# Normalised rows split in row layout and turned by DMA; reductions, weight loads and bias additions at other places

## The chip, the cores and the metric

One Trainium2 chip, all 8 cores. The 16 batch entries are divided, two per core, and the cores exchange nothing. Each core has TensorE (PE, matrix products into PSUM banks), VectorE (DVE), ScalarE (ACT), GpSimd (POOL) and SyncE (SP), whose queue issues nearly all DMAs here. The metric is the device time of the slowest core in microseconds (us).

## What is computed

```python
def _L0_xattn_ref(pcd_up, pcd_down, Wq, Wk, Wv, Wskip):
    q = jnp.einsum('oc,bcn->bon', Wq, pcd_up)
    k = jnp.einsum('oc,bcm->bom', Wk, pcd_down)
    v = jnp.einsum('oc,bcm->bom', Wv, pcd_down)
    scale = jnp.sqrt(jnp.asarray(C, dtype=q.dtype))
    energy = jnp.einsum('bcn,bcm->bnm', q, k) / scale
    attention = jax.nn.softmax(energy, axis=-1)
    x = jnp.einsum('bnm,bcm->bcn', attention, v)
    skip = jnp.einsum('oc,bcn->bon', Wskip, pcd_up)
    return skip + x
...
    x = x + _L0_xattn_ref(_layernorm(x, axis=-1), ctx_1024, Wq, Wk, Wv, Wskip)
    x = x + _L0_ffn_ref(_layernorm(x, axis=-1), lora_A, lora_B, W, bias, lora_weights)
```

`x` is (16, 256, 2048), the context (16, 256, 512), `W` 2048 x 2048. The FFN is `x W^T + bias` plus a sum of eight LoRA terms of rank 16 (together rank 128). All is float32.

## The kernel before

A core holds its two batches b = 0, 1 in SBUF as `xb`, 128 partitions of rows, two row tiles t each, 2048 columns. Matrix products are made in float16: every operand is split into a high part and the low rest, and a product is three passes (`three_passes`, lines 1001 to 1003: high x high, high x low, low x high). ACT makes the high part (a copy into float16), DVE or POOL the low one (a subtraction). Operands are scaled by powers of two beforehand, found from their largest magnitude; a maximum over all partitions goes through PE by a small product with a constant (`whole_sum` line 1024, `columns_turned` line 1027).

**Attention** runs in eight steps s, four column blocks of 512 for each batch. In step s PE does `skip(s)` (12 matmuls), `energies(s+1)` (24), for s = 5, 6, 7 some transposes, then `reductions(s)` and `attention(s)` (24, two halves t). DVE does in step s: `normalise(s+2)`, the statistics of the block added in step s-1, four maxima of the energies s+1 (`negated_max`), the low halves of four probability tiles (`probability_lo`), and adds the two halves of attention s to `xb` (`attention_added`, line 774). ACT makes exponentials and high parts. SP turns each of the four split probability tiles by a DMA transpose (line 274), in order of issue; PE's attention waits for all four. Between them SP issues loads of the first weight quarter (1 MB a chunk, four chunks), and from step 5 on chunks of the second. POOL makes the low parts of the normalised input (line 561) and of the weights' first quarter (line 572, four operations each).

**Rows for the FFN.** After a batch's steps its rows are normalised again (line 793). PE turns them in groups of four 128 x 128 blocks (`rows_transposed`, line 1080; 8 groups a batch) into a PSUM bank; ACT takes the high part from the bank (line 438), DVE the low part (line 798), both into `yT`. The groups of batch 0 stand in steps 5 (two), 6 (two) and 7 (four); those of batch 1 between the matmuls of the FFN product (q = 0, rt = 1).

**FFN.** Four quarters q of 512 output columns, in each four row tiles rt of 16 x 3 matmuls (`ffn`). After rt = 2 of q = 0 PE computes `lora_down` for both batches (2 x 48 matmuls of 256 columns), which needs `a_split`; each later product has a `lora_up` among its matmuls, which needs `h_split` from `lora_lo` on DVE. POOL adds the bias to `xb` ahead of the results (`add_bias`, line 566; sixteen operations in all, four of them ahead of the low parts of LoRA A and B, twelve behind them). The bias arrives in `yn[0]`, when that is free.

What decides the order is the written order on each engine and the semaphores. Several buffers are used twice: `arena` holds keys, values, the turned probabilities of even steps, LoRA's raw matrices and later the odd weight quarters; `yT_store` holds early inputs, the turned probabilities of odd steps, then the turned rows.

Of the kernel before, what the change touches and what calls it, by code (L numbers as in the profile page):

```python
# [12 lines left out]
P = 128  # L13
# [22 lines left out]
def xattn_ffn(nc, x, ctx_, wq, wk, wvT, wskipT, lora_aT, lora_bT, lora_w, wT, bias, out):  # L36
# [10 lines left out]
    GK = NC // P  # L47
    GROUPS = CT * KT // GK
    assert B == 2 and CT == 2 and M == NC and STEPS == 4 and Q == 4 and lora_aT.shape[2] == P

    with ExitStack() as stack:
# [46 lines left out]
        yn_early = part(0, 2).bitcast(F32)  # L98
# [106 lines left out]
        yt_done, y_hi, y_lo = sem("yt_done"), sem("y_hi"), sem("y_lo")  # L205
# [10 lines left out]

        PER_TILE = KT // GK
        AT_STEP = {5: (0, 1), 6: (2, 3), 7: (4, 5, 6, 7)}
        GROUP_BANK = [[4, 5, 6, 7, 0, 1, 2, 3], [4, 5, 6, 7, 4, 5, 6, 7]]

        def y_part(b, g, q):
            t, k0 = g // PER_TILE, g % PER_TILE * GK
            return yT[b][:, q, k0:k0 + GK, t * P:(t + 1) * P]

        def group_bank(b, g):
            return bank[GROUP_BANK[b][g]]

# [10 lines left out]
        def _(sp):  # L238
# [75 lines left out]
        def _(act):  # L314
# [121 lines left out]
            def rows_hi(b, g):  # L436
                act.wait_ge(yt_done, GROUPS * b + g + 1)
                act.activation(y_part(b, g, 0), group_bank(b, g)[:, :].rearrange("p (k r) -> p k r", k=GK),
                               ACT.Copy).then_inc(y_hi, 1)
# [40 lines left out]
            for s in range(S):  # L480
# [3 lines left out]
                def rows():  # L484
                    for g in AT_STEP.get(s, ()):
                        rows_hi(0, g)
# [19 lines left out]
            for g in range(4):  # L506
                rows_hi(1, g)
            lora_a_scaled()
            for g in range(4, 6):
                rows_hi(1, g)  # L510
            lora_a_hi()
            for g in range(6, GROUPS):
                rows_hi(1, g)
            lora_b_hi()
            for q in range(1, Q):

                act.wait_ge(w_ready, q + 1)
                if q == 1:
                    act.wait_ge(att_done, CT * S)
                else:  # L520
                    act.wait_ge(ffn_done, RT * (q - 1))
                for c in range(WC):
                    weight_hi(q, c)
# [6 lines left out]
        def _(pool):  # L530
# [73 lines left out]
            for q in range(1, Q):  # L604
                for rt in range(RT):
                    add_bias(q, rt)
# [3 lines left out]
        def _(dve):  # L610
# [185 lines left out]
            def rows_lo(b, g):  # L796
                dve.wait_ge(y_hi, GROUPS * b + g + 1)
                dve.tensor_tensor(y_part(b, g, 1), group_bank(b, g)[:, :].rearrange("p (k r) -> p k r", k=GK),
                                  y_part(b, g, 0), ALU.subtract).then_inc(y_lo, 1)
# [94 lines left out]
            for s in range(S):  # L894
# [4 lines left out]
                if s == 3:  # L899
                    dve.wait_ge(w_sum, WC)  # L900
                    dve.tensor_reduce(w_rows, w_part, AX_X, ALU.max).then_inc(w_max, 1)
                if s == 4:
                    rows_stats(0)
                if s + 1 < S:
                    for t in range(NT):
                        negated_max(s + 1, t)
                if s == 1:
# [9 lines left out]
                if s + 1 < S:  # L917
                    inverse_sum(s + 1, 0, 1)
                    for g in AT_STEP.get(s, ()):
                        rows_lo(0, g)  # L920
                    probability_lo(s + 1, 0)
                    inverse_sum(s + 1, 2, 3)
                    probability_lo(s + 1, 1)
                if s == 0:
# [338 lines left out]
```

## Time and profile before

| | |
|---|---|
| time, median of 3 runs | 356.2 us (354.43 to 356.46) |
| the profiled execution | 357.39 us, of it 355.6 us span on the slowest core |
| spans of the eight cores | 340.6 to 355.6 us |
| mean granted clock, slowest core | 0.984 |
| PE busy | 327.6 us (92%) |
| DVE busy | 228.1 us (64%) |
| ACT busy | 134.0 us (38%) |
| POOL busy | 77.3 us (22%) |
| chain that ended last | PE 54%, DVE 24%, issue 7%, ACT 6%, POOL 4%, DMA 4% |

Busy shares are means over the whole span. Matmuls are pipelined, so that a row's duration (0.38 us) is longer than the distance to the next one. In rows of the timeline the bracket gives the idle time of the engine ahead of the instruction and what ended it; "x4" joins instructions that follow one another. PEclk is the granted clock, 1.00 being 2.4 GHz.

### The profile page before, as it was taken

The page shows a single profiled execution, that of the slowest core. Times are in us where ns is not written, and L with a number is a line of the kernel's source. Part 1 is how long each engine was busy: PE and PEld are TensorE (multiplying, and loading weights), DVE is VectorE, ACT ScalarE, POOL GpSimd, SP SyncE. Part 2 cuts the span into 40 slices and gives each one's busy share as a digit, 9 for nine tenths or more (in the row PEclk, how much of TensorE's full clock was granted, in tenths as well). Part 3 has the DMA queues.
Part 4 walks back from the last instruction along what each step waited for, and adds up shares of the span by engine and source line. Part 5 has one row for each costly group of instructions (what it writes and reads, how often), then busy time and mean ns, then how long its engine had stood idle before and what let it go on. Part 6 is the DMA issues. An engine that isn't in the chain of part 4 may idle for free.

```text
span 355.6 us, 4029 instructions; the slowest of 8 cores (340.6 to 355.6 us)
## 1 busy us (share of the span) xinstructions
PE 327.6 (92%) x1538; PEld 159.0 (45%) x1538; DVE 228.1 (64%) x378; ACT 134.0 (38%) x188; POOL 77.3 (22%) x73
## 2 busy tenths in 40 slices
PE   5998988987899999699999559999999999999995
PEld 2474433433444445245548324444444444444442
DVE  0098989888898998377968995905549255410101
ACT  1045983839858699502861400007100071000000
POOL 0021342060261732810499700000000000000000
PEclk9999999999999999899999969999999999999999
DMA  7990489415246367690300079001537001000000
GB/s 184 269 334 40 85 269 240 87 31 105 46 87 118 121 118 189 161 359 0 122 0 2 0 248 332 11 0 24 215 118 236 31 3 56 31 0 29 31 29 29
DMA packets 40851, 39.06 MB, mean 110 GB/s; under 512 B 34688, under 2 KB 34944, under 8 KB 38016
## 3 DMA queue, kind: packets, MB, share of 16 engines
q1 hardware_dynamic: 40688, 38.54, 38.1%
q10 hardware_dynamic: 144, 0.26, 0.4%
q8 instruction: 12, 0.20, 0.2%
q14 instruction: 7, 0.06, 0.0%
HBM read 26.21 MB, written 4.19 MB: 86 GB/s over the span
## 4 chain that ended last, share of the span: by engine, by line
PE 54%; DVE 24%; issue 7%; ACT 6%; POOL 4%; DMA 4%; SPq 1%; ACTq 0%; DVEq 0%; POOLq 0%
PE bank L1001 16%; PE bank L1003 16%; PE bank L1002 16%; DVE rowmax L746 4%; DVE xn L741 3%; PE bank L1010 3%; ACT prob L378 3%; DVE xb L774 2%; DVE w_split L648 2%; DVE stats L781 2%; PE bank L1017 2%; DMA yT_store<-in_wk 2%; DVE split_slot L648 2%; DVE nmax L756 1%; POOL xb L566 1%
## 5 line engine op out<-in xcount | busy, mean ns | idle before, releaser
L1001 PE MATMUL bank<-w_split,yT_store 128*128 128x512 f16 x128 | 48.9, 382 | 0.0
L1002 PE MATMUL bank<-w_split,yT_store 128*128 128x512 f16 x128 | 48.8, 381 | 0.0
L1003 PE MATMUL bank<-w_split,yT_store 128*128 128x512 f16 x128 | 48.8, 381 | 0.0
L1002 PE MATMUL bank<-arena,yT_store 128*128 128x512 f16 x128 | 48.5, 379 | 0.0
L1003 PE MATMUL bank<-arena,yT_store 128*128 128x512 f16 x128 | 48.5, 379 | 0.0
L1001 PE MATMUL bank<-arena,yT_store 128*128 128x512 f16 x128 | 48.5, 379 | 0.0
L1001 PE MATMUL bank<-arena 128*128 128x512 f16 x96 | 36.4, 379 | 3.6 <-DMA arena<-w_split 2.0
L648 DVE SCALAR_TENSOR_TENSOR arena<-w_raw,scalars,arena 128x2048 f16<-128x2048 f32 x8 | 33.1, 4143 | 6.7 <-POOL b_split L572 4.6
L1003 PE MATMUL bank<-arena 128*128 128x512 f16 x96 | 36.4, 379 | 0.0
L1002 PE MATMUL bank<-arena 128*128 128x512 f16 x96 | 36.4, 379 | 0.0
L846 DVE SCALAR_TENSOR_TENSOR xb<-bank,scalars,xb 128x512 f32<-128x512 f32 x16 | 12.0, 748 | 30.9 <-PE bank L1003 30.9
L433 ACT ACTIVATE arena<-w_raw,scalars 128x2048 f16<-128x2048 f32 x8 | 15.5, 1995 | 39.4 <-DVE scalars L810 39.4
L856 DVE SCALAR_TENSOR_TENSOR xb<-bank,scalars,xb 128x512 f32<-128x512 f32 x16 | 11.9, 749 | 27.0 <-PE bank L1003 26.9
L378 ACT ACTIVATE prob<-bank,nmax,scalars 128x512 f32<-128x512 f32 x32 | 24.8, 777 | 7.4 <-DVE nmax L756 7.4
L803 DVE TENSOR_REDUCE scalars<-w_raw 128x1 f32<-128x2048 f32 x12 | 27.4, 2282 | 0.2
L572 POOL TENSOR_TENSOR w_split<-w_raw,w_split 128x512 f16<-128x512 f32 x16 | 19.0, 1220 | 24.7 <-ACT w_split L430 24.7
L566 POOL TENSOR_TENSOR xb<-xb,yn 128x512 f32<-128x512 f32 x16 | 19.7, 1260 | 18.3 <-DMA yn<-in_bias 18.3
L433 ACT ACTIVATE w_split<-w_raw,scalars 128x2048 f16<-128x2048 f32 x4 | 7.7, 1994 | 40.7 <-DVE scalars L810 40.7
L561 POOL TENSOR_TENSOR arena<-xn,arena 128x512 f16<-128x512 f32 x14 | 16.1, 1171 | 29.0 <-ACT arena L372 29.0
L746 DVE TENSOR_REDUCE rowmax<-bank 128x1 f32<-128x512 f32 x32 | 21.8, 680 | 0.0
L1003 PEld LDWEIGHTS bank<-w_split,yT_store 128*128 128x128 f16 x128 | 12.6, 98 | 15.3 <-issue 0.5
L1001 PEld LDWEIGHTS bank<-arena,yT_store 128*128 128x128 f16 x128 | 12.6, 98 | 15.0
(155 smaller groups left out, 544.5 us busy)
## 6 DMA issues: line engine op xcount, KB each, us to landing
w_raw<-in_wT SPq DMA_DIRECT2D x16, 1024.0 KB, 6.3
out_x<-xb SPq DMA_DIRECT2D x16, 256.0 KB, 3.7
xb<-in_x SPq DMA_DIRECT2D x3, 1024.0 KB, 17.4
yT_store<-in_ctx SPq DMA_DIRECT2D x2, 512.0 KB, 8.2
arena<-in_lora_aT SPq DMA_DIRECT2D x1, 1024.0 KB, 9.4
arena<-in_lora_bT SPq DMA_DIRECT2D x1, 1024.0 KB, 11.4
yn<-in_bias SPq DMA_DIRECT2D x1, 1024.0 KB, 4.7
xb<-in_x SPq DMA_DIRECT2D x1, 512.0 KB, 15.1
```

Of the source, the lines that this page charges most:

```text
L378: act.activation(prob[:, t, :], ebank[t][:, :], ACT.Exp, bias=nmax[:, col(t)], scale=escale[s // STEPS], accum_out=rsum[:, col(t)]).then_i ...
L433: act.activation(w_part_of(q, c, 0), w_chunk(c), ACT.Copy, scale=w_sc[q % 2].scale).then_inc(w_hi, 1)
L561: pool.tensor_tensor(xn[:, s % 2, 1, t, :], xn32[:, t, :], xn[:, s % 2, 0, t, :], ALU.subtract).then_inc(xn_lo, 1)
L566: pool.tensor_tensor(chunk, chunk, bias_sb[:, cols(q)], ALU.add).then_inc(biased, 1)
L572: last = pool.tensor_tensor(lo[:, cols(i)], raw[:, cols(i)], hi[:, cols(i)], ALU.subtract)
L648: return dve.scalar_tensor_tensor(out=lo, in0=raw, scalar=scale, in1=hi, op0=ALU.mult, op1=ALU.subtract)
L746: dve.tensor_reduce(rowmax[:, col(t)], ebank[t][:, :], AX_X, ALU.max).then_inc(max_done, 1)
L803: chain(dve.tensor_reduce(w_part[:, c:c + 1], w_chunk(c), AX_X, ALU.max, apply_absolute_value=True))
L846: dve.scalar_tensor_tensor(out=chunk, in0=lora_bank[rt % 2][:, :], scalar=lora_scale, in1=chunk, op0=ALU.mult, op1=ALU.add).then_inc(lora_ ...
L1001: pe.matmul(dst, lhs[0], rhs[0], start=first, stop=False)
L1002: pe.matmul(dst, lhs[0], rhs[1], start=False, stop=False)
L1003: return pe.matmul(dst, lhs[1], rhs[0], start=False, stop=last)
```

## The change

- `rows_transposed` and its PSUM banks are gone, in both batches. A row tile is now split before it is turned: ACT writes the high part of the normalised rows in two halves of 1024 columns, DVE the low part, both into `arena` (`y_rows`), reading SBUF. SP then turns 4 blocks of 128 x 1024 for each tile by DMA (`rows_turned`, sixteen transposes in all). Tile 0 of batch 0 is split in step 5, tile 1 in step 6, both of batch 1 after step 7.
- The second normalisation of batch 0's rows is done one tile in step 4 and one in step 5 (before: both in step 4), both into `yn[0]`.
- `reductions(s)` on PE stands between the two halves of attention s, no longer ahead of both. On DVE `w_rows` of step 3 stands behind `probability_lo(4, 1)`, and what reads the reductions stands behind the first addition of attention.
- The statistics `second_stats(0)` stand at the end of step 0, and `probability_lo(1, 2)` and `(1, 3)` ahead of the first addition.
- Loads of the second weight quarter come one step later; the last one and the bias stand behind the sixteen transposes. The sum over LoRA's maxima is asked for in the middle of the product (0, 1) instead of behind its fourth tile.
- POOL's twelve later bias additions each wait for the FFN product one quarter ahead of theirs.

```diff
+            def rows_turned(b, t):
+                turned = yT_store[:, b].rearrange("p (f r) -> p f r", f=2 * KT)
+                blocks = 2 * N // P // 4
+                for i in range(4):
+                    if i % 2 == 0:
+                        sp.wait_ge(y_hi if i == 0 else y_lo, 2 * (CT * b + t + 1))
+                    sp.dma_start_transpose(turned[:, i * blocks:(i + 1) * blocks, t * P:(t + 1) * P],
+                                           y_rows(b, t)[:, i * blocks * P:(i + 1) * blocks * P]).then_inc(y_in[b][t], 16)
+
             for s in range(S):
                 probabilities_turned(s)
+                if s in (5, 6):
+                    rows_turned(0, s - 5)
...
-                if s >= 5:
-                    sp.wait_ge(w_lo, s - 4)
-                    load_w(1, s - 5)
+                if s >= 6:
+                    sp.wait_ge(w_lo, s - 5)
+                    load_w(1, s - 6)
...
+            sp.wait_ge(w_lo, 3)
+            load_w(1, 2)
+            sp.wait_ge(att_done, CT * S)
+            rows_turned(1, 0)
+            rows_turned(1, 1)
             sp.wait_ge(w_lo, WC)
             load_w(1, WC - 1)
 
-            sp.wait_ge(yt_done, GROUPS + PER_TILE)
             sp.dma_start(bias_sb, bias.partition_broadcast(P)).then_inc(bias_in, 16)
...
+            def rows_hi(b, t):
+                if b or t:
+                    last = (0, 0) if t and not b else (0, 1)
+                    act.wait_ge(y_in[last[0]][last[1]], 64)
+                act.wait_ge(yn_done, CT * b + t + 1)
+                for i in range(2):
+                    half = slice(i * HALF, (i + 1) * HALF)
+                    act.activation(y_rows(b, t)[:, half], yn[b * t][:, half], ACT.Copy).then_inc(y_hi, 1)
...
             for q in range(1, Q):
                 for rt in range(RT):
+
+                    pool.wait_ge(ffn_done, RT * (q - 1) + rt + 1)
                     add_bias(q, rt)
...
+            def rows_lo(b, t):
+                for i in range(2):
+                    dve.wait_ge(y_hi, 2 * (CT * b + t) + i + 1)
+                    half = slice(i * HALF, (i + 1) * HALF)
+                    dve.tensor_tensor(y_rows(b, t)[:, N + i * HALF:N + (i + 1) * HALF], yn[b * t][:, half],
+                                      y_rows(b, t)[:, half], ALU.subtract).then_inc(y_lo, 1)
...
-                if s == 3:
-                    dve.wait_ge(w_sum, WC)
-                    dve.tensor_reduce(w_rows, w_part, AX_X, ALU.max).then_inc(w_max, 1)
...
+                if s + 1 < S:
+                    inverse_sum(s + 1, 0, 1)
+                    if s in (5, 6):
+                        rows_lo(0, s - 5)
+                    probability_lo(s + 1, 0)
+                    inverse_sum(s + 1, 2, 3)
+                    probability_lo(s + 1, 1)
+                if s == 3:
+                    dve.wait_ge(w_sum, WC)
+                    dve.tensor_reduce(w_rows, w_part, AX_X, ALU.max).then_inc(w_max, 1)
...
                 if s == 0:
                     second_maxima()
+                    second_stats(0)
...
-                if s == 4:
-                    rows_normalise(0, 0, yn[0])
-                    rows_normalise(0, 1, yn_early)
+                if s in (4, 5):
+                    rows_normalise(0, s - 4, yn[0])
             added_stats(S - 1)
...
                     mm.then_inc(att_done, 1)
+                    if t == 0:
+                        reductions(s)
...
-                for g in AT_STEP.get(s, ()):
-                    rows_into_bank(s, g)
-                reductions(s)
                 attention(s)
```

On PE, around the reduction of step 3. Before, it stands behind the last matmuls of energies 4 and ahead of all of attention 3:

```order
L1003 MATMUL bank<-arena 128x512
L1027 MATMUL bank<-ident,scalars 1x128 [waits w_max,x1_done]
L1001 MATMUL bank<-yT_store,arena 128x512 [waits pT_in3,pT_in2,v_lo,pT_in1,pT_in0]
L1002 MATMUL bank<-yT_store,arena 128x512
L1003 MATMUL bank<-yT_store,arena 128x512
```

Now it stands between attention 3's twelfth matmul and its thirteenth, ahead of skip 4, which has the wait for `diag_ok`:

```order
L1012 MATMUL bank<-yT_store,arena 128x512
L1036 MATMUL bank<-ident,scalars 1x128 [waits w_max,x1_done]
L1010 MATMUL bank<-yT_store,arena 128x512
L1011 MATMUL bank<-yT_store,arena 128x512
L1012 MATMUL bank<-yT_store,arena 128x512
```

PE passes through the same 24 matmuls, and its wait for `w_max` has moved twelve of them on. On DVE, where `w_max` comes from (`w_rows` in the column store `scalars`), before:

```order
L781 BN_STATS stats<-xb 128x6 [waits x1_done] x2
L901 TENSOR_REDUCE scalars<-scalars 128x1 [waits w_sum]
L746 TENSOR_REDUCE rowmax<-bank 128x1 [waits e_done]
L756 TENSOR_SCALAR nmax<-rowmax,scalars 128x1 [waits max_done]
```

and now, behind the maxima and the first two probability tiles:

```order
L657 SCALAR_TENSOR_TENSOR split_slot<-prob,rinv,split_slot 128x512 [waits prob_hi]
L924 TENSOR_REDUCE scalars<-scalars 128x1 [waits w_sum]
L783 SCALAR_TENSOR_TENSOR xb<-bank,scalars,xb 128x512 [waits att_done]
L657 SCALAR_TENSOR_TENSOR w_split<-prob,rinv,w_split 128x512 [waits prob_hi]
L691 TENSOR_REDUCE scalars<-bank 1x1 [waits summed]
L657 SCALAR_TENSOR_TENSOR w_split<-prob,rinv,w_split 128x512 [waits prob_hi]
```

The reduction moved behind fifteen instructions of its step, and what reads PE's answer (line 691) behind the first addition. In SP's queue, steps 6 and 7 before (`w_raw` is a weight load, `h_split`, `split_slot` and `yT_store` hold the split probabilities):

```order
L262 DMA w_raw<-in_wT 128x2048 [waits w_lo]
L274 DMA_TRANSPOSE arena<-h_split 128x8x128 [waits prob_lo,att_done]
L274 DMA_TRANSPOSE arena<-split_slot 128x8x128 [waits prob_lo]
L274 DMA_TRANSPOSE arena<-yT_store 128x8x128 [waits prob_lo] x2
L262 DMA w_raw<-in_wT 128x2048 [waits w_lo]
L274 DMA_TRANSPOSE yT_store<-h_split 128x8x128 [waits prob_lo,att_done]
```

and now, with the transposes of the rows (line 274 of the new kernel, out of `arena`) ahead of each:

```order
L274 DMA_TRANSPOSE yT_store<-arena 128x8x128 [waits y_hi]
L274 DMA_TRANSPOSE yT_store<-arena 128x8x128
L274 DMA_TRANSPOSE yT_store<-arena 128x8x128 [waits y_lo]
L274 DMA_TRANSPOSE yT_store<-arena 128x8x128
L265 DMA_TRANSPOSE arena<-h_split 128x8x128 [waits prob_lo,att_done]
L265 DMA_TRANSPOSE arena<-split_slot 128x8x128 [waits prob_lo]
L265 DMA_TRANSPOSE arena<-yT_store 128x8x128 [waits prob_lo] x2
```

Four transposes of rows came ahead of the four of probabilities 6, and the same four stand again ahead of those of step 7, with a weight load between.

## Rows read from the trace of the kernel before

**Rows 1.** Timeline of PE: start us, duration us, engine, line, operation, tiles [idle before]

```profile
46.90 0.38 PE L1001 MATMUL bank<-arena 128*128 128x512 f16 x1 [0.89 <-DMA arena<-w_split]
...
89.83 0.38 PE L1027 MATMUL bank<-ident,scalars 128*1 128x128 f32 x2 [3.39 <-DVE scalars L901]
90.28 0.38 PE L1001 MATMUL bank<-yT_store,arena 128*128 128x512 f16 x1
...
145.18 0.38 PE L1001 MATMUL bank<-yT_store,arena 128*128 128x512 f16 x1 [3.24 <-DMA yT_store<-yT_store]
...
152.04 0.38 PE L1001 MATMUL bank<-w_split,yT_store 128*128 128x512 f16 x1
...
208.28 0.61 PE L1001 MATMUL bank<-b_split,h_split 128*128 128x512 f16 x1 [7.51 <-DVE h_split L648]
```

**Rows 2.** Stretches: us, busy us (count) of PE PEld DVE ACT POOL, clock, DMA share, GB/s

```profile
128.00:130.00 2.00, 2.00 (x11) 0.88 (x9) 2.00 (x5) 1.97 (x2) 0.00 (x0) 1.00 1.01 187
146.00:149.60 3.60, 3.60 (x10) 1.31 (x9) 0.04 (x1) 1.12 (x1) 2.40 (x3) 0.53 0.45 134
149.60:152.00 2.40, 2.40 (x12) 1.07 (x11) 0.71 (x1) 0.00 (x0) 2.09 (x2) 1.00 0.96 352
208.30:211.00 2.70, 2.70 (x7) 1.01 (x8) 2.70 (x2) 0.00 (x0) 0.00 (x0) 0.50 0.92 300
240.00:285.00 45.00, 45.00 (x212) 20.57 (x210) 24.72 (x21) 7.69 (x4) 0.00 (x0) 1.00 0.37 123
```

**Rows 3.** Instructions of DVE lines 648, 741, 798: duration ns min/median/max

```profile
L648 DVE SCALAR_TENSOR_TENSOR arena<-w_raw,scalars,arena x4: 2337/2338/16749, 187.9 to 211.1; 128x2048 f16<-128x2048 f32 x4
...
L741 DVE TENSOR_SCALAR xn<-xb,mv,rstd x14: 537/544/1382, 29.8 to 116.3; 128x512 f32<-128x512 f32 x14
...
L798 DVE TENSOR_TENSOR yT_store<-bank,yT_store x16: 679/681/692, 122.5 to 178.2; 128x512 f16<-128x512 f32 x16
```

**Rows 4.** Timeline of POOL

```profile
119.80 2.27 POOL L561 TENSOR_TENSOR arena<-xn,arena 128x512 f16<-128x512 f32 x2
...
178.83 4.50 POOL L572 TENSOR_TENSOR a_split<-arena,a_split 128x512 f16<-128x512 f32 x4
...
187.76 14.72 POOL L566 TENSOR_TENSOR xb<-xb,yn 128x512 f32<-128x512 f32 x12
```

**Rows 5.** Timeline of the SP queue

```profile
137.09 3.32 SPq L274 DMA_TRANSPOSE yT_store<-split_slot  x1
140.45 2.63 SPq L274 DMA_TRANSPOSE yT_store<-yT_store  x2
```

**Rows 6.** The chain of waits, in order of time: start us, us, what

```profile
112.60 1.25 DVE yn L793
...
163.21 0.44 PE bank L1080 x4
...
169.01 4.74 DMA yn<-in_bias
```

**Rows 7.** Timeline of DVE

```profile
49.59 2.47 DVE L689 BATCH_NORM_STATS2 stats<-xb 128x6 f32<-128x512 f32 x4
...
89.54 0.14 DVE L901 TENSOR_REDUCE scalars<-scalars 128x1 f32<-128x4 f32 x1
...
96.40 0.74 DVE L774 SCALAR_TENSOR_TENSOR xb<-bank,scalars,xb 128x512 f32<-128x512 f32 x1
...
105.15 0.68 DVE L746 TENSOR_REDUCE rowmax<-bank 128x1 f32<-128x512 f32 x1
...
121.35 0.68 DVE L746 TENSOR_REDUCE rowmax<-bank 128x1 f32<-128x512 f32 x1
```

**Rows 8.** Timeline of ACT, 1024 columns

```profile
98.00 1.06 ACT L365 ACTIVATE arena<-yT_store 128x1024 f16<-128x1024 f32 x1
```

**Rows 9.** DMA issues: tiles, queue, count, KB each, median us to landing

```profile
arena<-in_lora_aT SPq DMA_DIRECT2D x1, 1024.0 KB, 9.4
...
arena<-w_split SPq DMA_TRANSPOSE x6, 3.2
```

More of the change, by code:

```diff
@@ L97, in xattn_ffn @@
         yn = [sb("yn", [P, N], F32)[:, :], prob[:, :, :].rearrange("p t m -> p (t m)")]
-        yn_early = part(0, 2).bitcast(F32)
+        HALF = N // 2
         k0_raw = prob[:, 0:CT, :]
@@ L204, in xattn_ffn @@
         yn_done, biased = sem("yn_done"), sem("biased")
-        yt_done, y_hi, y_lo = sem("yt_done"), sem("y_hi"), sem("y_lo")
+        y_hi, y_lo = sem("y_hi"), sem("y_lo")
+        y_in = [[sem(f"y_in{b}{t}") for t in range(CT)] for b in range(B)]
         h_done, h_hi, h_lo = sem("h_done"), sem("h_hi"), sem("h_lo")
@@ L214, in xattn_ffn, with y_rows @@
         X0_LOADS = ((0, 0, 4), (1, 0, 2), (1, 2, 3), (1, 3, 4))
[L217 to L226, printed above, removed]
+        def y_rows(b, t):
+            return part(2, 2) if b and t else part(0, 2)
         def w_chunk(c):
@@ L906, in _ @@
                         negated_max(s + 1, t)
+                if s + 1 < S:
+                    inverse_sum(s + 1, 0, 1)
+                    if s in (5, 6):
+                        rows_lo(0, s - 5)
[5 more added lines that the diff above has]
+                    dve.tensor_reduce(w_rows, w_part, AX_X, ALU.max).then_inc(w_max, 1)
+                if s == 0:
+                    probability_lo(s + 1, 2)
+                    probability_lo(s + 1, 3)
+                attention_added(s, 0)
+                if 0 < s < S - 1:
+                    probability_lo(s + 1, 2)
                 if s == 1:
@@ L916, in _ @@
                     weight_scale(0, scratch(4)[:, 0:1])
[L917 to L924, printed above, removed]
-                    second_stats(0)
-                if s == S - 1:
-                    for g in AT_STEP[s]:
-                        rows_lo(0, g)
-                attention_added(s, 0)
-                if s + 1 < S:
-                    probability_lo(s + 1, 2)
+                if 0 < s < S - 1:
                     probability_lo(s + 1, 3)
@@ L948, in _ @@
             dve.tensor_scalar(coef[:, 1:2], coef[:, 0:1], LORA_SCALE, None, ALU.mult).then_inc(coef_ok, 1)
-            dve.wait_ge(yt_done, GROUPS)
             rows_normalise(1, 0, yn[0])
             rows_normalise(1, 1, yn[1])
+            rows_lo(1, 0)
             lora_a_max()
+            rows_lo(1, 1)
             lora_b_max()
-            for g in range(GROUPS):
-                rows_lo(1, g)
-                if g == 1:
-                    dve.wait_ge(ab_all, 1)
-                    lora_scales(bank[1][:, 0:2])
-                if g % 2:
-                    weight_max(1, g // 2)
+            weight_max(1, 0)
+            dve.wait_ge(ab_all, 1)
+            lora_scales(bank[1][:, 0:2])
+            for c in range(1, WC):
+                weight_max(1, c)
             add_result(0, 0)
@@ L1112, in ffn @@
                     pe.wait_ge(result, n - RT + 1)
+                else:
+                    pe.wait_ge(y_in[b][t], 64)
                 for k in range(KT):
```

60 lines of the change are left out of this document (11 added, 49 removed).

## The prediction

> **What bounds the kernel now.** I read four views: the engine's own waits, the timelines, the stretches, and the instructions of one line.
>
> Each core does eight attention steps (s = 0 to 7) and then the feed-forward part (FFN), which starts when TensorE (PE) reaches the first weight tile at 152.04 [rows 1]. From there PE is the limit. It multiplies without a gap to the end (45.00 us busy of 45 in a later stretch), except for one wait of 7.51 us for DVE at 208.28, followed by 2.7 us at half clock (0.50, the 1.2 GHz level) [rows 1, 2]. That wait has a long history. `weight_lo(1,0)` on DVE took 16.749 us where its twins take 2.338 [rows 3], while POOL ran twelve bias additions in 14.72 us, from 187.76 [rows 4]. The small `lora_lo`, which PE needed, stood behind it.
>
> Ahead of the FFN three things run nearly level. DVE is the chain. PE is full too: from attention 3 at 90.28 to its wait before attention 7 at 145.18 (3.24 us) [rows 1]. SP ends it: it issues a transpose every 1.3 us, with the 16 DMA engines at 1.01 of their time meanwhile [rows 2, 5], so transposes hardly overlap.
>
> **The change part by part.** I sum against this execution: 355.6 us span, 357.39 with what lies around it. The median of the runs is 356.2, and I put the difference on that.
>
> *Gains in the FFN.* Eight groups of transposes leave PE: 8 x 0.44 = 3.5 [rows 6]. The 7.5 wait goes. The half-clock stretch behind it: 2.7 us at 0.50 did 1.4 us of work, so 1.4. Sum 12.4. The new `ffn_done` waits on POOL hold back additions 4 to 12 of the twelve; they cost nothing, since each is used one quarter later and DVE is busy 24.7 of 45 us there [rows 2].
>
> *Step 0.* DVE adds attention 0 before, not after, four statistics (2.47 us). Attention 0 starts on PE at 46.90 [rows 1]; its 24 matmuls of 0.215 (212 in 45 us [rows 2] give 0.212) end at 52.1. DVE's statistics began at 49.59 [rows 7]; now two subtractions and one addition (2.0) stand there, so it is at the second addition at 51.6 and waits until 52.2: **+0.6**.
>
> *Step 3.* Behind the moved wait on PE stand the second half of attention 3, skip 4 and energies 5, and DVE waits for the last. PE now needs `w_max` between the halves of attention 3. First half: 90.7 to 93.3 (half of 5.2). DVE gives `w_max` only behind `probability_lo(4,1)`: before, `attention_added` stood there at 96.40 [rows 7]; plus 0.6, less the diagonal (0.2) no longer ahead of it, plus the reduction itself and its release, 0.3 (89.54 on DVE to 89.83 on PE): 97.1. After the small product the matmuls resume 0.45 later (89.83 to 90.28 [rows 1]), at 97.6. Before, they ran at 92.9. PE is **4.7 late**, and it had no slack of its own.
>
> *Step 4.* Energies 5 end at 108.0. DVE reads the last of them at 105.15 in the trace [rows 7], now 108.15: DVE **+3.0**; `attention_added(4,1)` ends 115.6. `w_ready` slips to 114.4, for this and because it now stands behind the probabilities and an addition. PE has its reduction and skip 5 by 116.1, energies 6 by 121.3.
>
> *Step 5.* One row normalisation (1.25 [rows 6]) moved on from step 4, and `normalise(7)` no longer meets POOL (two of about 0.5 for two of 1.38 [rows 3]): DVE catches up; its last maximum of energies 6 is at 121.5 (121.35 before) [rows 7]. Then the rows. ACT splits 2048 columns where it split 1024: two of 1.0 (1.06 for 1024 [rows 8]) against about 1.1 in all. DVE subtracts 2 x 1.2 (estimate: half of the 2.338 for 2048 from SBUF [rows 3]) against 2 x 0.68. Worse is the source. From PSUM this subtraction took 0.68 with POOL busy beside it (its maximum is 0.692) [rows 3]; from SBUF with two inputs it is of the kind that starved for 16.7. POOL's weight difference 0 follows `w_ready`: ACT 114.4 to 118.3, POOL four operations of 4.5, then `normalised_lo(7)` 2.27 [rows 4], to 125.1. So `rows_lo` runs 125.1 to 127.5, four subtractions and two additions of 0.66 and two small waits end step 5 at 131.8, and the other normalisation brings it to 133.1.
> SP turns the rows first and probabilities 6 behind them: 127.5 + 2.6 + 5.2 issues + 1.9 landing (3.2 less the 1.3 of the issue [rows 9]) = 137.2, which is when attention 6 can start; PE is ready for it at 134.3 (121.3 + 5.2 + 2.6 + 5.2).
>
> The rows show two ways of meeting POOL: `weight_lo`, with two inputs from SBUF, took 16.749 beside twelve POOL instructions, so it waited for the whole series; `normalise`, with one, took at most 1.382 for 0.54, so it waited for less than one POOL instruction (1.14) [rows 3, 4]. `rows_lo` has two inputs from SBUF, and I take the series. The Trainium skill, page "SBUF — State Buffer", section "SBUF: two separate sides", states that a DVE operation with two SBUF inputs and a GpSimd operation hold the shared ports for one whole instruction each while the other blocks, and that PSUM-fed ones stay out of it. By that this change moves the subtraction to the wrong side, and the trace agrees (0.692 at most from PSUM); that it can be shut out for twelve instructions, the row shows and the rule does not make so long: by the rule alone `rows_lo` would start 1.2 earlier and the sum be 1.2 lower.
>
> *Steps 6, 7.* Statistics (1.2) and the first two maxima (0.85 each) put `exponential(7,1)`'s end at 136.8; ACT's split ends 138.75. SP: four row transposes of 1.3 to 144.0 (the last two wait for DVE a little), weight load 0.4, first probability transpose 1.3; the second took 3.32 right behind a weight load [rows 5]; two more 2.6; landing 1.9: 153.6. Attention 7 took 6.86 (145.18 to 152.04), 3.6 us of it at clock 0.53 [rows 1, 2]: the FFN starts at about 160.5, **+8.5**.
>
> *New wait for the bias.* POOL needs the bias (4 additions, a third of 14.72: 4.9) before the difference of lora A (4.50) [rows 4]. SP issued it at 169.01; now behind eight row transposes and a weight load. With FFN start T: last addition 0.8, statistics 1.2 + 0.6, POOL 0.95, normalisation 1.26 bring the first rows at T + 4.8, ACT's split T + 6.7, eight transposes of 1.3 T + 17.1, load and issue T + 17.8. Landing alone 4.74, behind one load as `lora_aT` 9.4 [rows 6, 9]; I take 7.5 (4.7 plus 2.9 for 1 MB: 352 GB/s in the fullest stretch [rows 2]). T + 25.3 + 4.9 + 4.5 = T + 34.7. PE is at `lora_down` after three products of 10.4, T + 31.1: **+3.6**, between 0.8 and 5.5 by the two landings. Idle of this length cost 1.7 in attention 7 (6.86 for 5.2), after 3.24, and nothing after 3.39 at 89.83, where the matmuls ran on at full pace [rows 1]: 0 to 1.7, I take **+1.4**. `lora_lo` is then due 0.4 late, three additions (3.7) still starving `weight_lo(1,0)`: **+0.4**. Row tiles themselves arrive in time (T + 12 for T + 20.7). The second maximum for the weights is due at T + 26.1 for T + 26.5: nothing.
>
> Sum: -12.4 + 8.5 + 3.6 + 1.4 + 0.4 = +1.5. **357.7 us.**
>
> **The rivals.**
> *A, balance (0.42)*: the sum above, 353 to 360: what PE gains in the FFN is spent ahead of it and at the bias.
> *B, faster (0.28)*: PE's 4.7 in step 3 is absorbed and POOL does not starve the row subtraction, because DVE gets in between POOL's instructions as `normalise` did (a maximum of 1.38 [rows 3]). Then only SP's added transposes count: y_hi at 134.4 as before, FFN start 156, +3.9; the bias lands alone, +0.8. -12.4 + 4.7 = -7.7: 348.5. For it: `normalise` shows that DVE can get in. Against it: between 90.28 and attention 7 PE's rows show hardly any idle [rows 1].
> *C, slower (0.30)*: four loads (w twice, lora A, lora B) are issued at about 152 and the row transposes of batch 1 stand behind them in SP's queue. If they are still in flight at T + 6.7, each transpose can block as the second one did (+2.0 for one load). Two such blocks: bias +4, wait 7.6 instead of 3.6: 361.7. It decides if the bias lands later than T + 27.6. For it: the transpose of 3.32 [rows 5]. Against: 4 MB at 352 GB/s take 12 us, just done at 166 to 167.
> *D, POOL yields after one instruction (within A's 0.42)*: `rows_lo` waits as `normalise` did, so it starts by 123.9 in step 5 (-1.2), and `weight_lo(1,0)` is not starved by three additions (-0.4): 356.1, still in the balance. That is the case of the skill's rule on the page "SBUF — State Buffer". For it the row of 1.382, against it that of 16.749.
>
> **How the numbers follow.** Predicted is A. The middle is bounded by 1% (3.6 us), about what a measurement of this kernel can tell from no change. B's floor 348.5 has little beyond it, C's point is 361.7; the bounds of the unknown costs (bias 0.8 to 5.5, clock 0 to 1.7 at two waits) are inside. 350.5 to 362 leaves 1 in 10 on each side; A's own is 353 to 360. Faster 0.28, same 0.42, slower 0.30.
>
> **What would show it.** Step 3: a PE wait of near 4 us for the `w_max` reduction between two halves of attention 3. Step 5: `rows_lo` much longer than 1.2. FFN start near 160. PE wait for POOL's a_split before `lora_down`, none of 7.5 in the last product of the first quarter. FFN start near 156 would make B right; a bias landing after T + 28 C. The forecast is wrong if transposes overlap each other, or if PE catches up the 4.7 before step 6.

## The result and the profile after

The changed kernel takes 363.47 us (median of 4; 362.72 to 363.66) against 356.33 us (median of 4; 354.43 to 356.96) before: a ratio of 1.021 [1.017, 1.026]. It is slower, clear of the noise, and above the upper end of the range (362); whether by more than 2% the interval leaves open. In three of the comparisons below the chip ran some cores at a lower clock, whatever the kernel: there I read only cores above a granted clock of 0.95 ("the clocked cores"), or the time at which the FFN starts, and give no ratio.

The profiled execution took 363.32 us, with a span of 361.4 us on core 5, the core that was also the slowest before (355.6): +5.8 where the forecast said +1.5. From the page of the changed kernel, busy time by engine, and the chain that ended last:

```profile
PE 327.4 (91%) x1474; PEld 153.6 (43%) x1474; DVE 216.6 (60%) x370; ACT 133.6 (37%) x180; POOL 82.0 (23%) x73
...
PE 57%; DVE 20%; SPq 7%; DMA 6%; ACT 4%; POOL 3%; issue 3%; ACTq 0%; DVEq 0%; POOLq 0%
```

What PE waited for on core 5 (us in total, times, longest):

```profile
PE bank L1010 <- DMA yT_store<-yT_store: 7.8, 1, 7.8
PE bank L1010 <- POOL a_split L579: 4.6, 1, 4.6
PE bank L1010 <- DVE scalars L654: 3.9, 1, 3.9
PE bank L1036 <- DVE scalars L924: 3.1, 1, 3.1
PE bank L1010 <- DMA arena<-yT_store: 2.7, 1, 2.7
```

Three waits of [rows 1] were 3.39, 3.24 and 7.51. The last is gone; five stand here, and all five have their place in PE's timeline below, with the start of the FFN (162.98, in [rows 1] 152.04) and the end of the LoRA products (212.23):

```profile
69.23 0.61 PE L1010 MATMUL bank<-arena,wsk 128*128 128x512 f16 x1 [3.88 <-DVE scalars L654]
...
97.04 0.38 PE L1036 MATMUL bank<-ident,scalars 128*1 128x128 f32 x2 [3.09 <-DVE scalars L924]
...
101.59 0.43 PE L1010 MATMUL bank<-arena,wsk 128*128 128x512 f16 x1
...
138.55 0.38 PE L1010 MATMUL bank<-arena 128*128 128x512 f16 x1 [2.67 <-DMA arena<-yT_store]
...
155.97 0.58 PE L1010 MATMUL bank<-yT_store,arena 128*128 128x512 f16 x1 [7.80 <-DMA yT_store<-yT_store]
...
162.98 0.38 PE L1010 MATMUL bank<-w_split,yT_store 128*128 128x512 f16 x1
...
199.56 0.37 PE L1010 MATMUL bank<-yT_store,a_split 128*128 128x256 f16 x1 [4.59 <-POOL a_split L579]
...
212.23 0.38 PE L1010 MATMUL bank<-w_split,yT_store 128*128 128x512 f16 x1
```

The stretches behind each of these waits (us, busy us and count of PE, PEld, DVE, ACT, POOL, then clock, DMA share, GB/s). The clock was below full behind every one of the five:

```profile
69.00:72.00 3.00, 2.77 (x7) 1.03 (x8) 3.00 (x7) 2.97 (x3) 0.00 (x0) 0.50 0.83 159
96.00:100.00 4.00, 2.96 (x11) 1.21 (x12) 2.98 (x6) 3.36 (x5) 0.53 (x1) 0.78 1.19 123
138.50:142.00 3.50, 3.45 (x10) 1.34 (x11) 3.46 (x8) 3.50 (x8) 0.66 (x1) 0.60 0.34 66
156.00:159.50 3.50, 3.50 (x9) 1.25 (x10) 0.00 (x0) 0.00 (x0) 0.57 (x1) 0.50 0.88 260
200.00:208.00 8.00, 8.00 (x57) 6.32 (x56) 4.04 (x2) 0.39 (x1) 8.00 (x6) 0.75 0.01 2
```

DVE and POOL where they meet, first DVE's timeline, then POOL's. `rows_lo` in step 5 is the row at 124.15, beside POOL's `normalised_lo(7)` at 124.27; the weights and bias additions meet at 203.9:

```profile
122.97 0.69 DVE L755 TENSOR_REDUCE rowmax<-bank 128x1 f32<-128x512 f32 x1
...
124.15 3.34 DVE L809 TENSOR_TENSOR arena<-yn,arena 128x1024 f16<-128x1024 f32 x2
...
203.96 6.56 DVE L657 SCALAR_TENSOR_TENSOR arena<-w_raw,scalars,arena 128x2048 f16<-128x2048 f32 x2 [10.01 <-POOL b_split L579]
```

```profile
124.27 4.23 POOL L568 TENSOR_TENSOR arena<-xn,arena 128x512 f16<-128x512 f32 x2
...
190.03 4.94 POOL L573 TENSOR_TENSOR xb<-xb,yn 128x512 f32<-128x512 f32 x4 [23.52 <-DMA yn<-in_bias]
194.93 4.49 POOL L579 TENSOR_TENSOR a_split<-arena,a_split 128x512 f16<-128x512 f32 x4
...
203.83 7.82 POOL L573 TENSOR_TENSOR xb<-xb,yn 128x512 f32<-128x512 f32 x3
```

SP's queue: the turned rows (L274), the probabilities (L265), the bias (L301):

```profile
125.00 6.10 SPq L274 DMA_TRANSPOSE yT_store<-arena  x4
...
139.71 5.28 SPq L274 DMA_TRANSPOSE yT_store<-arena  x4
...
146.96 4.20 SPq L265 DMA_TRANSPOSE yT_store<-split_slot  x1
...
170.06 11.24 SPq L274 DMA_TRANSPOSE yT_store<-arena  x8
...
181.96 0.43 SPq L301 DMA_DIRECT2D yn<-in_bias  x1
```

**All eight cores, not one.** The prediction read core 5 of the kernel before. Its 16.749 us for `weight_lo(1,0)` [rows 3] is not what most cores show. The same line on core 0:

```profile
L648 DVE SCALAR_TENSOR_TENSOR arena<-w_raw,scalars,arena x4: 2695/3095/3351, 185.2 to 200.6; 128x2048 f16<-128x2048 f32 x4
```

and POOL's twelve additions on core 0, which took 14.72 on core 5 [rows 4]:

```profile
185.09 22.96 POOL L566 TENSOR_TENSOR xb<-xb,yn 128x512 f32<-128x512 f32 x12
```

Only cores 1, 5 and 6 had DVE shut out (16.7 us) and a PE wait of 7.5 to 7.7. On the other five DVE and POOL took turns, and PE waited for nothing behind the start of its FFN. With the start of the FFN on PE, and the rest of the span behind it (span less start):

| | FFN starts, cores 0 to 7, mean | from there to the end | mean span |
|---|---|---|---|
| before | 144.96 to 152.04, 148.9 | 194.5 to 194.6 on five cores, 203.6 to 204.9 on cores 1, 5, 6 | 347.0 |
| after | 156.93 to 162.98, 159.8 | 198.1 to 199.3 on all | 358.6 |

The FFN starts 10.9 us later. From there on, three cores gain 5 us and five lose 4. The mean core is 11.5 us longer; that the slowest is only 5.8 longer is because it had been a shut-out core.

### The profile page after: what moved, and what is told of

The parts are those of the page before. It is cut to its first block, busy times and chain, and to the rows that moved or that the text cites. A ratio compares the mean times of both kernels' runs of the same rounds, so it can differ in the third digit from the quotient of the medians.

```text
span 361.4 us, 3892 instructions; the slowest of 8 cores (356.2 to 361.4 us)
## 1 busy us (share of the span) xinstructions
PE 327.4 (91%) x1474; PEld 153.6 (43%) x1474; DVE 216.6 (60%) x370; ACT 133.6 (37%) x180; POOL 82.0 (23%) x73
## 4 chain that ended last, share of the span: by engine, by line
PE 57%; DVE 20%; SPq 7%; DMA 6%; ACT 4%; POOL 3%; issue 3%; ACTq 0%; DVEq 0%; POOLq 0%
PE bank L1010 17%; PE bank L1011 17%; PE bank L1012 17%; SPq L274 4%; DVE rowmax L755 3%; PE bank L1019 3%; SPq L265 2%; DMA yn<-in_bias 2%; DVE stats L790 2%; PE bank L1026 2%; DVE xb L783 2%; DMA yT_store<-in_wk 2%; DVE xn L750 1%; ACT prob L384 1%; POOL xb L573 1%
## 5 line engine op out<-in xcount | busy, mean ns | idle before, releaser
L573 POOL TENSOR_TENSOR xb<-xb,yn 128x512 f32<-128x512 f32 x16 | 24.2, 1522 | 115.5 <-PE bank L1012 92.0
L1010 PE MATMUL bank<-arena 128*128 128x512 f16 x96 | 37.6, 392 | 5.0 <-DMA arena<-yT_store 2.7
L1011 PE MATMUL bank<-arena 128*128 128x512 f16 x96 | 37.6, 392 | 0.0
L1012 PE MATMUL bank<-arena 128*128 128x512 f16 x96 | 37.4, 390 | 0.0
L657 DVE SCALAR_TENSOR_TENSOR arena<-w_raw,scalars,arena 128x2048 f16<-128x2048 f32 x8 | 21.3, 2676 | 13.5 <-POOL b_split L579 10.0
L857 DVE SCALAR_TENSOR_TENSOR xb<-bank,scalars,xb 128x512 f32<-128x512 f32 x16 | 12.0, 749 | 29.1 <-PE bank L1012 29.1
L867 DVE SCALAR_TENSOR_TENSOR xb<-bank,scalars,xb 128x512 f32<-128x512 f32 x16 | 12.0, 750 | 28.8 <-PE bank L1012 26.8
L568 POOL TENSOR_TENSOR arena<-xn,arena 128x512 f16<-128x512 f32 x14 | 18.1, 1310 | 29.8 <-ACT arena L378 29.8
L579 POOL TENSOR_TENSOR w_split<-w_raw,w_split 128x512 f16<-128x512 f32 x16 | 17.9, 1151 | 26.1 <-ACT w_split L436 26.1
L783 DVE SCALAR_TENSOR_TENSOR xb<-bank,scalars,xb 128x512 f32<-128x512 f32 x16 | 11.9, 746 | 18.5 <-PE bank L1012 18.5
L1010 PE MATMUL bank<-yT_store,arena 128*128 128x512 f16 x32 | 13.4, 417 | 9.1 <-DMA yT_store<-yT_store 7.8
```

The costliest lines, as they stand in the source:

```text
L568: pool.tensor_tensor(xn[:, s % 2, 1, t, :], xn32[:, t, :], xn[:, s % 2, 0, t, :], ALU.subtract).then_inc(xn_lo, 1)
L573: pool.tensor_tensor(chunk, chunk, bias_sb[:, cols(q)], ALU.add).then_inc(biased, 1)
L579: last = pool.tensor_tensor(lo[:, cols(i)], raw[:, cols(i)], hi[:, cols(i)], ALU.subtract)
L657: return dve.scalar_tensor_tensor(out=lo, in0=raw, scalar=scale, in1=hi, op0=ALU.mult, op1=ALU.subtract)
L783: dve.scalar_tensor_tensor(out=chunk, in0=abank[s % 2][t][:, :], scalar=oscale[b], in1=chunk, op0=ALU.mult, op1=ALU.add).then_inc(x1_done, 1)
L1010: pe.matmul(dst, lhs[0], rhs[0], start=first, stop=False)
```

## The experiments

### Is the long wait bound to this change? (e1, e5, e10; e2)

One line of the change alone, in the kernel before:

```diff
                 for rt in range(RT):
+                    pool.wait_ge(ffn_done, RT * (q - 1) + rt + 1)
                     add_bias(q, rt)
```

> The kernel before, with one thing of the change: each of POOL's twelve later bias additions waits for the FFN product one quarter ahead of its own. Theory (POOL's uninterrupted series of additions shuts out weight_lo(1,0) on DVE, which took 16.75 us there, and lora_lo stands behind it): PE's wait of 7.5 us at 208.3 and the 1.4 us lost at half clock behind it go, weight_lo(1,0) falls under 7 us, time 347.4 (356.3 - 8.9). Rival (three additions are still free to run at once and do most of the harm, or PE waited for the low parts of LoRA A and B): weight_lo(1,0) stays over 8 us and the time is 354 or more.

> The same kernel as e1 (before, with POOL's twelve later additions waiting for the FFN products), since e1's times are disturbed. In the kernel before, three of eight cores (1, 5, 6) have a weight_lo(1,0) of 16.7 us and PE's wait of 7.5 us behind it, on the other five POOL and DVE take turns and no wait is left; the slowest core was one of the three (355.6 us against 346.3 for the slowest of the others). Theory (whether DVE is shut out is decided anew on each core, and the waits cap it at three additions): no core over 6 us, time 348 to 350. Rival (the waits only trade one delay for another): within 2 us of the kernel before.

> The kernel before with GpSimd's bias additions of a query waiting for ffn_done, as e1 and e5, timed again since both were timed in disturbed calls. Theory: no core shows weight_lo shut out for twelve additions (no row above 6 us) nor PE's 7.5 us wait for lora_lo, and the slowest core's time is 346 to 348 us against 356 before, a ratio of 0.972 to 0.978. Rival: the slowest core's time is set by something else, and the ratio stays within 0.99 to 1.01.

In the profiles of all three none of the 24 cores shows a `weight_lo` above 5.74 us or a wait for `lora_lo`. e10 gives the time: **346.84 us against 356.55, ratio 0.976 [0.971, 0.980]**, and e5's profiled execution took 346.31. In e10's six runs no core took more than 347.1 us; in the eleven of the kernel before the slowest core took 350.7 to 355.2. On core 5, the line of [rows 3]:

```profile
L649 DVE SCALAR_TENSOR_TENSOR arena<-w_raw,scalars,arena x4: 2339/2346/5730, 186.2 to 201.1; 128x2048 f16<-128x2048 f32 x4
```

Six of the eight cores are still shut out, but for the three additions that POOL may now run in a row and no longer for twelve. The core at 5.73 shows POOL at its own pace, 3.70 for three; the core of the next fence takes turns, 7.82 for three. From POOL's timeline in e10, core 5:

```profile
186.03 3.70 POOL L566 TENSOR_TENSOR xb<-xb,yn 128x512 f32<-128x512 f32 x3
208.87 1.27 POOL L566 TENSOR_TENSOR xb<-xb,yn 128x512 f32<-128x512 f32 x1 [19.14 <-PE bank L1004]
```

and core 0:

```profile
185.79 7.82 POOL L566 TENSOR_TENSOR xb<-xb,yn 128x512 f32<-128x512 f32 x3
```

Every core takes 194.5 to 194.7 from the FFN's start to its end. The reverse, the waits out of the changed kernel:

```diff
                 for rt in range(RT):
-                    pool.wait_ge(ffn_done, RT * (q - 1) + rt + 1)
                     add_bias(q, rt)
```

> The changed kernel without the waits of POOL's bias additions for the FFN products. Theory (a series of POOL additions without waits between them shuts DVE out for all of its 14.7 us): weight_lo(1,0) takes 17 us, lora_lo comes at about 224.6 where PE needs it at 215.5, a wait of 9 us and 1.4 us of half clock behind it, time 374. Rival (DVE and POOL take turns one instruction at a time, as the 6.56 us of two weight_lo beside three additions in 7.82 us look in the changed kernel): each weight_lo takes at most 3.6 us, no wait for lora_lo, 363.5.

Cores 5 and 6 were shut out again, and the other six took turns. From the FFN's start to its end the clocked cores 0, 1 and 4 took 198.2 to 199.2, as in the changed kernel, and core 5 took 208.9 (span 371.3 at a clock of 0.949):

```profile
L656 DVE SCALAR_TENSOR_TENSOR arena<-w_raw,scalars,arena x4: 2335/2338/16729, 202.9 to 226.1; 128x2048 f16<-128x2048 f32 x4
...
  PE bank L1009: 8.4, 1
```

The wait of 8.4 is near the theory's 9; its time of 374 could not be tested. So the long wait hangs on POOL's twelve additions in a row, in either kernel, and one line removes it. That line gives 9.7 us on the slowest core, and 4.0 on the mean of the eight (347.0 to 343.0), since most cores had no such wait. The changed kernel has it too, and is 363.47 - 346.84 = 16.6 us above e10: this is what the rest of the change costs.

### Small sums late (e3, e7, e12; e11)

e3 moves one reduction back to where it stood:

```diff
                 if s:
                     added_stats(s - 1)
+                if s == 3:
+                    dve.wait_ge(w_sum, WC)
+                    dve.tensor_reduce(w_rows, w_part, AX_X, ALU.max).then_inc(w_max, 1)
...
-                if s == 3:
-                    dve.wait_ge(w_sum, WC)
-                    dve.tensor_reduce(w_rows, w_part, AX_X, ALU.max).then_inc(w_max, 1)
                 if s == 0:
```

> The changed kernel with the reduction of w_rows in step 3 back ahead of the maxima on DVE; PE's own reduction stays between the halves of attention 3. Theory (PE's wait of 3.1 us in step 3, and the matmuls at half clock behind it, are passed on through energies 5 to all that follows): no wait there, FFN start 4 us earlier than 163.0, time 359.5. Rival (SP's queue of transposes sets the FFN's start, and what is ahead of it is slack): energies 5 come earlier, the FFN starts within 1 us of 163.0, 363.5.

The 3.1 us wait went, and the FFN started at 155.8 on the mean, 4.0 earlier. The clocked cores 6 and 7 took 357.5 and 352.0. e7 and e12 (one kernel) also put the scales of stage 1, the diagonal and the weight scale back ahead of the probabilities:

```diff
+                if s == 1:
+                    dve.wait_ge(summed, 1)
+                    keys_scale(1, scratch(1)[:, 0:1])
+                    values_scale(1, scratch(1)[:, 1:2])
...
                 if s + 1 < S:
                     inverse_sum(s + 1, 0, 1)
```

> The changed kernel with the small sums as in the kernel before: on DVE w_rows ahead of the maxima, the scales and the diagonal ahead of the inverse sums, on PE each reduction ahead of both halves of attention. Theory (of the moved sums only that of step 3 is passed on, as e3's eight FFN starts, 4.0 us earlier in the mean, show): FFN start 4 us earlier, time 359.5. Rival (PE's wait of 3.9 us for v_scaled in step 2 and the half clock behind it are passed on as well): FFN start 6 us or more earlier than 159.8 in the mean, 357.5 or less.

> e7 again, which was timed in a disturbed call: the changed kernel with the sums, scales, diagonal and the reduction over w_part where they stood before. Theory: 5 us off the changed kernel's 363.5, so 357.5 to 359.5 for the slowest core, a ratio to before of 1.003 to 1.008. Rival: 3 us of it at most is seen (the later waits for a_lo and for the turned rows take the rest), 360.5 or more.

In e7 the clocked cores 0 to 3 start the FFN at 155.1, 5.1 earlier than the same cores of the changed kernel, and end 4.9 earlier (354.0). e12 took 368.35 us with no core above a clock of 0.94; its FFN starts at 157.3, only 2.5 earlier, and how much of that the clock took is open. The wait of 3.9 for `v_scaled` was thus worth about 1 at most, less than the cores of one execution differ. Then the late sums alone, in the kernel before (with e10's line), the edits of e7 reversed:

```diff
-                if s == 1:
-                    dve.wait_ge(summed, 1)
...
                 attention_added(s, 0)
                 if s + 1 < S:
                     probability_lo(s + 1, 2)
+                if s == 1:
+                    dve.wait_ge(summed, 1)
...
                     mm.then_inc(att_done, 1)
+                    if t == 0:
+                        reductions(s)
...
-                reductions(s)
```

> One part of the change alone, in the kernel before: the small sums, scales, diagonal and the last reduction over w_part are placed where the change has them (behind the first probability_lo and attention_added), and GpSimd's bias additions wait for ffn_done as in e10, so that no core can be shut out. TensorE still transposes the rows. Theory, from e7 (undisturbed cores 4.9 us shorter with the sums placed as before): PE waits about 4 us for v_scaled in stage 2 and 3 us for w_max in stage 3, the FFN starts about 5 us later than in e10 (148.4 on the mean), and the slowest core's time is 351 to 353 against 346.8 for e10. Rival: the stages absorb both waits, since the energies' maxima arrive late anyway, and the time stays within 1 us of e10.

My theory fell. With the sums late, the FFN starts at 150.1 on the mean, 1.7 later than in e10, not 5, and that at a lower clock (0.93 to 0.957). On core 3 PE's waits are

```profile
PE bank L1029 <- DVE scalars L914: 3.2, 1, 3.2
...
PE bank L1003 <- DMA yT_store<-yT_store: 0.4, 1, 0.4
```

where e10 waited 2.2 to 4.1 for the turned probabilities (`yT_store<-yT_store`): the late sums were taken out of that wait. In the changed kernel that wait is 7.7 to 9.4, yet it did not absorb them; a likely reason, which no run separates, is that the rows and transposes ahead of it move with DVE. The same placement costs 1.7 in one kernel and up to 5 in the other.

### Rows ahead of the probabilities, bias behind the rows (e4, e6)

```diff
                 probabilities_turned(s)
-                if s in (5, 6):
-                    rows_turned(0, s - 5)
+                if s in (6, 7):
+                    rows_turned(0, s - 6)
```

> The changed kernel with SP's four row transposes of each tile of batch 0 issued behind the probabilities of the next step (6 and 7) and not ahead of them. Theory (attention 6 and 7 wait because SP issues one transpose per 1.3 us and the four of the rows stand first): the waits of 2.67 us before attention 6 and 7.8 us before attention 7 shrink by 5.3 us together or more, FFN start near 157, time 357.5. Rival (the transposes only change places: ScalarE's split of the second tile waits for the first tile's transposes to release the buffer, or the FFN waits for its rows): gain under 1.5 us, 362 or more.

The FFN starts at 157.1, 2.7 earlier; the theory had counted 5.3 or more. PE's wait before attention 6 fell from 2.7 to 0.8 on core 5, but the one before attention 7 grew from 7.8 to 8.8. The rows share one buffer, and ACT now waited for it. From ACT's timeline, core 5:

```profile
136.38 2.01 ACT L449 ACTIVATE arena<-yn 128x1024 f16<-128x1024 f32 x2 [3.90 <-DMA yT_store<-arena]
```

The four clocked cores end at 357.5 on the mean, only 1.1 earlier than the changed kernel: behind the FFN's start PE now waits 1.6 to 4.1 for the second weight maximum, and still 2.9 to 4.6 for `a_split`.

e6 issues the bias between the two tiles of batch 1:

```diff
             rows_turned(1, 0)
+            sp.dma_start(bias_sb, bias.partition_broadcast(P)).then_inc(bias_in, 16)
             rows_turned(1, 1)
...
-            sp.dma_start(bias_sb, bias.partition_broadcast(P)).then_inc(bias_in, 16)
```

> The changed kernel with the bias DMA issued between the row transposes of tile (1,0) and those of (1,1), ahead of the last weight load. Theory (PE's 4.6 us wait for the low part of LoRA A and the half clock behind it come from the bias standing behind eight transposes and a load): both go, FFN shorter by 6 us, time 357.5. Rival (the bias, 1 MB into SBUF, holds up the last transposes and the weight load behind them, and PE waits for the maximum of the weights instead): PE's wait for w_max grows from 0.2 to 3 us or more, gain under 3 us, 360.5 or more.

The wait for `a_split` is gone on all cores. In its place PE waits 2.3 to 4.2 for the second weight maximum, whose last load still stands behind the transposes. The profiled execution took 359.84 us. Spans are 350.9 to 358.0, on the mean 354.1, 4.5 below the changed kernel: between theory and rival.

### All placements together (e8, e9)

e8 is e7 with e4, e6 and `a_split` as a second buffer for the rows (the waits that go with it are not shown):

```diff
-            return part(2, 2) if b and t else part(0, 2)
+            if t:
+                return part(2, 2) if b else a_split[:, :, :].rearrange("p q n -> p (q n)")
+            return part(0, 2)
```

e9 moves the last load as well:

```diff
             load_w(1, 2)
+            sp.wait_ge(w_lo, WC)
+            load_w(1, WC - 1)
             sp.wait_ge(att_done, CT * S)
```

> The changed kernel with the sums as in e7, the bias as in e6, and the row transposes of batch 0 behind the next step's probabilities as in e4, the second tile split into a_split (still free then) so that ScalarE doesn't wait for the first tile's transposes (3.9 us in e4). Theory (the three places are all that the change loses, and the missing transposes on PE are a gain of 3.5 us): mean FFN start near 150, no PE wait above 1.5 us behind it, time 346 to 349, no slower than e5. Rival (sixteen more transposes keep the 16 DMA engines busy 21 us in the stretch where weights and probabilities need them, so the FFN cannot start as early as before whatever their place): mean FFN start 153 or more, time over 351, slower than e5.

> The changed kernel with the small sums, scales and bias placed as in e8, and the last load of FFN weights (w_raw of part 1) issued ahead of the turned rows of query stage 1 instead of behind them. Theory: in e8 the last reduction over w_part waited 4.3 to 5.4 us on PE because that load stood behind the bias and the transposes; ahead of them it lands in time, that wait and its half clock go (about 6 us), and the undisturbed cores' spans fall from 348.5 to 342 to 344, level with e5 (341.6): what the change saves on TensorE (3.5 us of transposes) is then given back by the rows' way over DMA. Rival: the load and the transposes collide, attention 7 waits longer for its rows, and the mean stays at 347 or more.

e8: FFN at 149.7, as expected; its clocked cores took 345.9 to 352.0 (mean 348.5), with PE waiting 4.3 to 5.4 for the weight maximum, where the theory had no wait above 1.5. e9: that wait is gone, FFN at 150.2, **350.08 us, ratio to before 0.985 [0.981, 0.988]**. From the view of the cores:

```profile
core 3: 348.3 us, clock 0.976
core 4: 340.5 us, clock 0.985
```

Their PE waits, core 3 first, then core 4:

```profile
PE bank L1009 <- POOL a_split L579: 2.7, 1, 2.7
```

```profile
PE bank L1009 <- POOL a_split L579: 0.6, 1, 0.6
```

Core 4 goes from the FFN's start to its end in 340.5 - 148.6 = 191.9, against 194.5 in e10, so taking the transposes from TensorE does give 2.6 us or more there (3.5 had been counted). Over the cores the part is 191.9 to 197.6, mean 194.6: the wait for `a_split`, behind the bias, is 0.6 to 3.8 and eats the gain again, and the start is 1.8 later than e10's 148.4. The mean span, 344.8, is above the theory's 342 to 344 and above e10's 343.0. The rival (347 or more) fell. On the slowest core the way over DMA is still 3.2 us behind e10 (350.08 against 346.84), with all these placements.

## Why the prediction was wrong

The sum was +1.5; on its core it is +5.8, and on the mean core +11.5. What failed are terms of the sum. Ahead of the FFN, +8.5 was +10.9: the clock behind PE's wait of step 3 was put at nothing and cost 1.4, and SP's queue cost about 1 more in step 7. In the FFN, -7.0 was -5.1: the wait for the bias, the clock behind it and the gain from the transposes were all mis-sized. Together that is 4.3 of the 5.8 by which the median missed the forecast (363.47 for 357.7). Another 1.2 lies in the sample: the forecast put its difference on the median 356.2, while the execution that it was worked out from had taken 357.39. The outcome lies on the side of rival C, but C's mechanism, held transposes and a bias landing after T + 27.6, did not come.

**"The 7.5 wait goes", in the sum for -12.4.** On core 5 it did go (with 1.4 of clock). But five of eight cores never had it: on them the gains are 3.5. The prediction took one core's row of 16.749 as the kernel's. For the slowest core this made no difference: by the forecast's own terms core 7 would have come to 346.3 - 3.5 + 13.9 = 356.7, level with core 5's 355.6 + 1.5 = 357.1. It hid that by those same terms the five cores without the wait would each lose 10.4. The wait is also no result of the transposes: e10 has it removed by one line.

**Step 3, the main miss ahead of the FFN.** The place and the size of the wait were right: `w_max` reaches PE at 97.04 (forecast 97.1), attention resumes within 0.4. Taking [rows 1]'s 3.39 as proof, it was put at nothing for the clock. Here 3.09 of idle was followed by half clock: skip 4 starts at 101.59, where the forecast had 100.2 (97.6 and 2.6). That 1.4 stays: DVE's last maximum for energies 6 is at 122.97 (forecast 121.5), attention 6 starts at 138.55 (137.2). e3 shows 4.0 for the whole wait. The 3.39 was one core's luck, and the other cores of the kernel before could have said so. The same wait (3.24 to 3.40) left the clock full on cores 5 and 7, and was followed by 0.52 to 0.54 over the next 3.5 us on cores 1, 2, 3 and 6. The stretches behind it, core 5 first, then core 1 with its row:

```profile
89.80:93.30 3.50, 3.40 (x17) 1.50 (x18) 3.36 (x10) 2.86 (x7) 2.12 (x2) 1.00 0.03 7
```

```profile
84.69 0.59 PE L1027 MATMUL bank<-ident,scalars 128*1 128x128 f32 x2 [3.40 <-DVE scalars L901]
...
84.70:88.20 3.50, 3.50 (x10) 1.21 (x11) 3.35 (x10) 2.82 (x7) 2.08 (x2) 0.53 0.01 2
```

**Step 2 was missed.** PE's 3.9 for `v_scaled` is not in the prediction. It cost little: attention 3 still starts at 91.19, 0.9 later than before, against the 0.6 of step 0, and e7's FFN starts at most 1 earlier than e3's.

**Step 5, "I take the series".** Wrong in kind. `rows_lo` began at 124.15 and took 3.34 for two where 2.4 was the bare cost; POOL beside it took 4.23 where it took 2.27 alone [rows 4]. Neither was held to the end of the other's series: they took turns, as rival D had it. The Trainium skill, page "SBUF — State Buffer", section "SBUF: two separate sides", lets each block the other for one whole instruction, and here the trace agrees. The end, 127.5, was met by luck: the maxima came 1.5 later, and the turns cost less than the series would have.

**Steps 6 and 7.** `y_hi` was ready at 139.68 (forecast 138.75), and the transpose right behind a weight load was held 4.20 (3.32 in [rows 5]). Attention 7 starts at 155.97 (153.6), runs 7.01 us (6.86), and the FFN starts at 162.98 (160.5): +10.9 for +8.5.

**The bias wait.** The mechanism held. With T = 162.98, bias is issued at T + 19.0 (T + 17.8), POOL starts at T + 27.05 (T + 25.3), `a_split` is done at T + 36.4, PE is there at T + 32.0: 4.6 for 3.6. Rival C's point of T + 27.6 was not reached. The half clock behind it lasted: the LoRA products took 212.23 - 199.56 = 12.7 us, of them 8 at 0.75. In the kernel before they took 197.37 - 186.89 = 10.5 at full clock, so this cost 2.2 for the 1.4 taken:

```profile
186.89 0.27 PE L1001 MATMUL bank<-yT_store,a_split 128*128 128x256 f16 x1
...
197.37 0.38 PE L1001 MATMUL bank<-w_split,yT_store 128*128 128x512 f16 x1
```

`lora_lo` cost nothing (0.4 forecast), since `weight_lo(1,0)` took turns. Without the wait and its clock the FFN part is 198.4 - 4.6 - 2.2 = 191.6, against 194.5 on the cores of the kernel before that waited for nothing: the transposes gave about 2.9 for the 3.5 counted. So this part came out at -5.1 (203.6 to 198.4) for -7.0.

**The two parts together** are 2.4 + 1.9 = 4.3, the whole error on core 5. The order of the causes: clock behind idles (1.4 in step 3, 0.8 at the LoRA products), a busier SP queue (about 1 in step 7), the bias (1.0), the transposes (about 0.6), less the 0.4 of `lora_lo`. Not settled: how the 10.9 divides exactly, since e3, e4 and e7 interact, and e12's FFN start does not agree with e7's.

## What to carry to other kernels

Read the view of all cores before pricing a wait: a long row of one core may be a chance of that core, and then removing it is not worth its length to the others. Look for the one line of a large change that carries the gain: here a semaphore wait that breaks a run of twelve POOL instructions gave 9.7 us on the slowest core by itself, and the rest cost 16.6. Where work moves from an engine to a queue, move what that queue carried first: four placements won 13.4 us back (363.47 to 350.08), more than the transposes were ever worth.

## What was not expected of the hardware

Whether DVE, with two inputs from SBUF, is shut out for all of POOL's series or takes turns with it falls out differently from core to core in one execution: 16.7 against 3.35 us at most, POOL's twelve additions 14.7 against 23.0. The rule of taking turns holds on five cores of eight in the kernel before, and fails on three. Who came first does not decide it: on all eight cores POOL's first addition had started 0.12 to 0.14 us ahead of `weight_lo(1,0)`. What does, no run shows; waits that break POOL's series bound it (5.74 at most in e1, e5 and e10).

The length of an idle on PE does not tell the clock behind it. In one execution of the kernel before, 3.39 us left it full on two cores, and 3.24 to 3.40 were followed by about 0.53 over the next 3.5 us on four others. In the changed kernel, 2.67 and 3.09 were followed by 0.60 and 0.78 over the next 3.5 to 4 us; in e10 on core 5, 1.85 by 0.64 over the next 4.
